# Gate rows in spaced pieces, statistics first, and rows turned ahead of the query product in a two-layer conditioned transformer

**Profile.** The page is one execution under the profiler, slowest core; times in us unless marked ns, Lnnn a source line. Parts: engine busy times, 40 slices in busy tenths (PEclk is TensorE's granted clock), DMA queues, the critical chain, the costliest instruction groups (busy, mean ns, idle before and its releaser), DMA issues.

```text
span 254.4 us, 10119 instructions
## 1 busy us (share of the span) xinstructions
PE 233.3 (92%) x3871; PEld 174.4 (69%) x3871; DVE 167.6 (66%) x519; ACT 158.7 (62%) x396; POOL 154.2 (61%) x173
## 2 busy tenths in 40 slices
PE   5899799969999995699999999988988999999995
PEld 5676587767877863476667777856655567777775
DVE  7898797987989995245556656367879355563102
ACT  5469777856777758176444566797886575554340
POOL 4486756584775868235765567998786535553310
PEclk9999999999999999599999999999999999999999
DMA  6933434234246389033122212100000035323112
GB/s 200 327 108 95 129 114 120 92 109 129 94 129 221 106 202 206 13 96 109 46 82 82 69 56 82 41 3 6 1 3 3 0 92 159 119 94 117 41 44 82
DMA packets 25468, 24.32 MB, mean 96 GB/s; under 512 B 2656, under 2 KB 19808, under 8 KB 25312
## 3 DMA queue, kind: packets, MB, share of 16 engines
q1 hardware_dynamic: 24576, 21.70, 28.6%
q10 hardware_dynamic: 864, 2.24, 2.8%
HBM read 14.63 MB, written 7.73 MB: 88 GB/s over the span
## 4 chain that ended last, share of the span: by engine, by line
PE 61%; issue 9%; DVE 8%; POOL 7%; DMA 5%; SPq 5%; ACT 2%; DVEq 1%; POOLq 1%; ACTq 1%
PE y_trio L1338 15%; PE pair L1126 8%; PE bank L1126 4%; PE bank L1204 4%; PE y_trio L1126 4%; PE pair L1174 3%; PE bank L1094 3%; POOL h L386 3%; PE y_trio L1186 3%; PE bank L1345 3%; PE y_trio L1225 3%; PE bank L1154 2%; PE pair L1141 2%; POOL rstd L373 2%; DVE stats L565 2%
## 5 line engine op out<-in xcount | busy, mean ns | idle before, releaser
L1338 PEld LDWEIGHTS y_trio<-W,Kx 128*128 128x128 f32 x496 | 57.7, 192 | 6.4 <-issue 6.4
L879 ACT ACTIVATE xhat<-X,shift,rstd 128x128 f32 (+1 forms) x88 | 36.8, 483 | 37.7 <-POOL shift L375 37.7
L1338 PE MATMUL y_trio<-W,Kx 128*128 128x128 f32 x496 | 58.1, 275 | 0.0
L386 POOL TENSOR_TENSOR h<-hA,B 128x512 f32<-128x512 f32 x31 | 32.5, 1047 | 37.4 <-DVE hA L608 25.0
L373 POOL TENSOR_TENSOR rstd<-v_sb,minus_half 128x4 f32<-128x4 f32 x24 | 24.5, 1020 | 13.9 <-DVE v_sb L585 8.0
L1126 PE MATMUL pair<-h,W 128*128 128x512 f32 x62 | 29.8, 598 | 0.0
L394 POOL TENSOR_TENSOR Ss<-Sc,smax 128x512 f32<-128x512 f32 x16 | 16.8, 1050 | 19.3 <-DVE smax L637 19.1
L602 DVE STREAM_TRANSPOSE xT<-xhat 128x512 f32<-128x512 f32 x12 | 8.5, 711 | 25.5 <-ACT xhat L879 25.5
L409 POOL TENSOR_TENSOR yG<-yG,gate 128x512 f32<-128x512 f32 x16 | 20.3, 1269 | 6.9 <-DVE yG L619 5.9
L1204 PE MATMUL bank<-Vx,PT 128*32 128x36 f32 x1024 | 15.3, 202 | 9.0 <-issue 5.0
L1204 PEld LDWEIGHTS bank<-Vx,PT 128*32 128x32 f32 x1024 | 12.4, 110 | 14.3 <-issue 9.3
(11 more groups left out here) (171 smaller groups left out, 508.4 us busy)
## 6 DMA issues: line engine op xcount, KB each, us to landing
turned_scratch<-xT SPq DMA_DIRECT2D x12, 256.0 KB, 2.0
hTs<-turned_scratch SPq DMA_DIRECT2D x48, 64.0 KB, 2.0
values_scratch<-Vs SPq DMA_DIRECT2D x8, 288.0 KB, 2.2
Vx<-values_scratch SPq DMA_DIRECT2D x32, 72.0 KB
gate<-gates_scratch SPq DMA_DIRECT2D x8, 256.0 KB
gate<-gates_scratch SPq DMA_DIRECT2D x4, 512.0 KB, 8.9
out<-X SPq DMA_DIRECT2D x7, 256.0 KB, 2.3
Kx<-Ks SPq DMA_DIRECT2D x24, 64.0 KB, 1.9
```

What stands on the lines that cost most here:

```text
L386: pool.tensor_tensor(by_seq(h[:, p, :]), by_seq(hA[:, p, :]), B[:, seqs(gg)].unsqueeze(2).broadcast_to([P, GB, L]), ALU.add).then_inc(h_re ...
L879: last = act.activation(to, from_, ACT.Identity, bias=shift[:, p, t:t + 1], scale=rstd[:, p, t:t + 1])
L1338: last = pe.matmul(y[t // 2][:, P * t:P * (t + 1)], gT[:, p, n, P * t:P * (t + 1)], w(f"W2_{phase // 2}", n), start=(n == 0), stop=(n == N ...
```

**Timings so far.**

- time, median of three runs: 254.36 us (253.97 to 254.98)
- the profiled execution's own time: 256.31 us
- its span: 254.4 us
- PE busy: 233.3 us, 92%
- VectorE, ScalarE, GpSimd busy: 66%, 62%, 61%
- chain that ended last: PE 61%, issue 9%, DVE 8%, POOL 7%, DMA 5%, SPq 5%
- DMA share of 95 to 99 us, and of 99 to 104 us: 1.05, 0.51
- landing of the four gate transfers: 6.1 to 11.7 us, median 8.9

**Task.**

```python
# layer 0; shift, scale and gate come from silu(cond) @ Wt + bt
h = layernorm(x, g1, be1) * (1.0 + scale_msa) + shift_msa
x = x + gate_msa * attention(h, Wqkv, bqkv, Wproj, bproj)       # 16 heads of 8
h = layernorm(x, g2, be2) * (1.0 + scale_mlp) + shift_mlp
x = x + gate_mlp * (gelu(h @ W1 + b1) @ W2 + b2)
# layer 1
h = film(rmsnorm(x, norm1_w), cond, film1_w, film1_b)
x = x + softmax((h @ q_w + q_b) @ (h @ k_w + k_b).T * D ** -0.5) @ (h @ v_w + v_b) @ proj_w + proj_b
h = film(rmsnorm(x, norm2_w), cond, film2_w, film2_b)
x = x + gelu(h @ mlp_w1 + mlp_b1) @ mlp_w2 + mlp_b2
```

**Change tried.** The gates of the layer-0 MLP are spread group by group: four transfers of 64 KB for group 0 at the old place, groups 1 and 2 behind the two last weigh products of the attention, and group n + 3 behind the n-th exchange; GpSimd waits for the pieces that it needs. In the MLP steps VectorE takes the statistics ahead of the turn and aggregates ahead of the modulation, and GpSimd takes the power ahead of the shift. In the layer-1 attention TensorE turns the rows, and waits for what the values product needs, ahead of the query product.

```diff
-            for b in range(TB):
-                sp.dma_start(gate[L * b:L * (b + 1), 1, :, :].rearrange("p t d -> p (t d)"),
-                             gates_d[b, 1, :, :].rearrange("t d -> (t d)").unsqueeze(0)
-                             .broadcast_to([L, NT * D])).then_inc(gates_in[1], 16)
+            def spread_gates1(n):
+                wait(sp, gates_in[1], 16 * TB * n)
+                for b in range(TB):
+                    sp.dma_start(gate[L * b:L * (b + 1), 1, x_group(n), :].rearrange("p t d -> p (t d)"),
+                                 gates_d[b, 1, x_group(n), :].rearrange("t d -> (t d)").unsqueeze(0)
+                                 .broadcast_to([L, GN])).then_inc(gates_in[1], 16)
+            spread_gates1(0)
+            sp.wait_ge(pv_done, 2 * NG - 1)
+            spread_gates1(1)
+            sp.wait_ge(pv_done, 2 * NG)
+            spread_gates1(2)
...
             for n in range(7):
                 exchange(NG + 3 + n, 1)
+                if n < NG - 3:
+                    spread_gates1(n + 3)
...
# GpSimd, mlp step
+                    if phase == 1:
+                        power(gg + 3, 1 - p)
+                    elif known(g, 0, 5):
+                        power(gg + 3, 1 - p, NG)
                     if first:
                         add_shift(gg + 2, p, phase, g)
                     elif not (isinstance(g, int) and g == 1) and (phase == 1 or g < NG - 1):
                         add_shift(gg + 1, 1 - p, phase, g - 1)
                     if phase == 1:
-                        power(gg + 3, 1 - p)
-                    elif known(g, 0, 5):
-                        power(gg + 3, 1 - p, NG)
-                    if phase == 1:
-                        if isinstance(g, int) and g == 1:
-                            pool.wait_ge(gates_in[1], 16 * TB)
+                        pool.wait_ge(gates_in[1], 16 * TB * g)
                         add_gated(1, g - 1)
...
# VectorE, mlp step
+                    if phase == 1 or g < 5:
+                        row_stats(gg + 3)
+                        dve.wait_ge(stats_done, gg + 4 - skipped)
                     if not first and (phase == 1 or g < 6):
                         turn_rows(gg + 2, p, phase)
                     if phase == 1 or g < 5:
-                        row_stats(gg + 3)
-                        dve.wait_ge(stats_done, gg + 4 - skipped)
+                        aggregate(gg + 3, 1 - p, False, skipped)
                     if not (isinstance(g, int) and g < 2) and (phase == 1 or g < 7):
                         modulate_turned(gg + 1, 1 - p, phase)
-                    if phase == 1 or g < 5:
-                        aggregate(gg + 3, 1 - p, False, skipped)
...
# TensorE, layer-1 attention
                 scores1(g, p)
+                if not first:
+                    rows_T(2 * NG + g + 2, p)
+                    wait_values1(g - 1)
                 if known(g, 0, NG - 1):
                     queries1(g + 1, 1 - p)
                 if not first:
-                    wait_values1(g - 1)
-                    rows_T(2 * NG + g + 2, p)
                     values1(g - 1, 1 - p)
```

**Outcome.** The edit saved 3.2% of the run time.

The change takes 246.57 us (median of four runs, 246.19 to 247.37) against 254.67 us before: the ratio is 0.968, with a 95% interval of 0.9631 to 0.9728. The medians are 8.10 us apart. The profiled execution took 247.37 us, its span is 245.6 us.

The account below looks back on a forecast made before the run. TensorE, busy for 92% of the span, was taken to carry the kernel, so only gaps, slow-clock stretches and waits could be won. 6.4 + 1.3 + 1.3 = 9.0 us, 8.4 kept, gave 246.0 us, range 243.5 to 251.0.

Parts of the forecast that it names:

- small waits: Whole kernel: held back for new small waits, so that 8.4 of the summed 9.0 us were kept; 0.6 us.
- The gap at the gates: Layer-0 gate spreads: with 256 KB in flight the 5.03 us fetch gap and slow clock behind it go; net 6.4 us.
- the clock: Behind the gap at the gates: granted clock of 0.70 over 8 us costs about 2.4 us more, which should go.
- the Gelu: After the gates: about 1 us stays, since the next up product needs the first Gelu, which waits for its table load.
- The layer-0 MLP: MLP-0 steps: statistics and aggregation earlier cut the loop from 7.56 to about 6.1 us, TensorE becomes the limit; about 1.3 us.
- keep the gain at the gates from being lost in this MLP: Layer-0 MLP: the new orders were also to keep the first gain, 6.4 us at the gates, from being lost there.
- The layer-1 attention: Layer-1 attention: turning rows ahead of the 1.12 us query product shortens the loop through hA and h; 1.3 us, VectorE being busy.
- The strongest way to the other side: Gates and MLP: gap is cold code and stays, MLP steps held up 0.4 us each; about 256.5 us; slower 0.03.

**Why the prediction was right in its sum and wrong in one step.**

The forecast was 246.0 us, from 6.4 us at the gates, 1.3 us in the layer-0 MLP and 1.3 us in the layer-1 attention, less 0.6 us for small waits. The time is 246.57 us. The main cause of the gain is that TensorE's instruction fetch no longer waits behind 2 MB of gate rows: a gap of 5.03 us and the slow clock behind it are gone. With the gates spread in pieces and nothing else changed the kernel took 249.0 us, ratio 0.9769 (0.9738 to 0.9801). That the sum came out so close was partly luck. In the profiled executions the gates gave 5.77 us (0.63 less than counted), the layer-0 MLP lost 0.22 us (1.52 less), the layer-1 attention gave 2.43 us (1.13 more), and the 0.6 us held back made up more than half of the 1.02 us still missing.

**The gap at the gates, counted as 6.4 us: the mechanism was right, and it gave 5.77 us.** The reading was that TensorE stood for 5.03 us on "issue" because an instruction fetch queued behind the 2 MB of gate rows. The traces show a packet of 16 KB on the instruction queue: in the kernel before it moves 10.5 us behind the first gate issue, and TensorE goes on 2.6 us behind it. With three quarters of the gate bytes in the first burst it moves after 8.4 us and the gap is 3.05 us; with half, after 5.7 us and the gap is 0.65 us; with pieces of an eighth, as in the change, after 4.7 us and there is none. The gain has three terms, all in the windows between the last weigh product and the first down product: the gap, 5.03 us; the work of the stretch, the same 93 matmuls, which kept TensorE busy for 8.79 us at a mean granted clock of 0.75 and now takes 6.66 us at 1.00, 2.13 us; and the wait for the first Gelu that comes to light when the gap is gone, 1.39 us on the other side. 5.03 + 2.13 - 1.39 = 5.77 us, the difference of that stretch (13.82 to 8.05 us). The forecast had 2.4 us for the clock and 1 us for the Gelu.

The Trainium skill, "Runtime: NRT & Kernel Launch", section "Instruction fetch mechanics", says that the sequencer refills its instruction memory in blocks of 16 KiB over a DMA queue of its own while it executes, and that crossing a block costs little that shows. The trace agrees with the size (18 packets in 0.29 MB, 16 KB each) and, where the gates moved in pieces of 256 KB and no gap showed, with the small cost; behind a burst of 2 MB the crossing cost 5.03 us, and there the measurement decides.

**The layer-0 MLP, counted as 1.3 us: the step that failed.** The claim was that statistics ahead of the turn cut the loop of statistics, power, normalisation and turn from 7.56 to 6.1 us, so that TensorE, at 7.0 us a step, becomes the limit. The stretch from the first to the last down product went from 49.08 to 49.30 us, and with the new orders of VectorE and GpSimd in the MLP steps alone the kernel took 254.92 us, ratio 0.9997 (0.9968 to 1.0026). The forecast followed VectorE's half of this part and put the other half, GpSimd's power ahead of its shift, at nothing without a reason. That order puts the power, 1.0 to 1.5 us, into the path that lets the up product start (down product, its move by VectorE, statistics, turn, aggregation, power, shift, up product), and two steps of 7.5 and 7.7 us, from one up product to the next, remain. With only GpSimd's old order put back in the kernel after, the stretch is 48.03 us, TensorE is busy for 48.02 us of it, and the kernel took 245.7 us. So VectorE's new order is worth 1.06 us (49.09 us with the gates in pieces and all orders old, to 48.03 us), close to the 1.3 us that was counted, and GpSimd's power first takes 1.27 us back.

In the steps with the power first two more things lengthen the path: the power takes 1.51 instead of 1.02 us where it runs beside VectorE's modulation, and VectorE's product of four columns takes 0.99 instead of 0.22 us where it runs beside GpSimd's update of X. Both are gone with GpSimd's old order and VectorE's new one. In the kernel before the product of four columns took 0.82 to 0.91 us in six steps too, beside GpSimd's shift, so that the 1.06 us can hold some of this as well. How much of the 1.27 us and of the 1.06 us is the order as such, and how much these two, was not taken apart. The Trainium skill, "SBUF — State Buffer", section "Who interferes with whom", says that a VectorE instruction with two inputs in SBUF contends with a GpSimd instruction that reads SBUF, and that whoever comes second is held up; the pairs seen here, with 0.99 against 0.22 us and 1.51 against 1.02 us, agree with that.

The forecast also held that the new orders keep the gain at the gates from being lost in this MLP. That was wrong as well: with the gates in pieces and the old orders the stretch is 49.09 us, as long as the 49.08 us with the gap.

**The layer-1 attention, counted as 1.3 us: the mechanism was right, the size was not; it gave 2.43 us.** The rows turned ahead of the query product take that product (1.12 us) out of the loop in which VectorE modulates the turned rows (hA), GpSimd adds the shift (h) and TensorE makes the next query product. The forecast held that VectorE, busy for 22 of 28 us, would keep half of it. It did not: with this order alone changed the stretch fell from 32.82 to 30.40 us and the kernel took 252.36 us, ratio 0.9884 (0.9858 to 0.991). TensorE's idle time in the stretch fell from 3.49 us (32.82 less 29.33 busy) to 1.42 us (30.40 less 28.98), and steps of 3.78 and 3.87 us became steps of 3.60 and 3.36 us. A busy share of 79% was no bound; TensorE's idle time in the stretch, with its waits for h of up to 0.66 us a step, was what to count.

**The strongest way to the other side did not come.** It had the gap stay as cold code and the MLP steps 0.4 us longer each. The gap follows the bytes of the burst, and of the delays in the MLP steps only 0.2 us in all are left over against before. GpSimd does wait for gate pieces in two steps of the change, 0.87 and 1.53 us. But with the new MLP orders alone, where all gates had landed long before, it waits 0.87 and 1.47 us at the same two places, for VectorE; and with GpSimd's shift first and the pieces issued in the same way TensorE hardly idles. So the pieces are not what sets the step.

**What to carry to other kernels.**

A gap of an engine on "issue" in the middle of a run of equal instructions, with the DMA engines full, is worth a look at the instruction queue: if its one packet moves only as the burst ends, spread the burst, and count the slow clock behind the gap as well as the gap. When a step's order is changed, follow the path to the bottleneck's next instruction through every engine whose order changes, not only through the loop that was the longest. A busy share said little here about whether an engine would hold a gain back; the waits of the bottleneck within a step said more.

**What the runs showed of the hardware.**

TensorE goes on 2.6 to 2.9 us behind the moment at which its 16 KB instruction packet moves, in five traces with a gap. With the gates in pieces of 256 KB the packet came, by estimate, 0.7 us ahead of need: it moved at 94.8 us, 2.6 us later is 97.4 us, and the 45th matmul was due at about 98.1 us (the run starts at 97.55, and 44 matmuls took 0.60 us in the kernel before).

The granted clock fell behind the long gaps only. In the kernel before, windows of the stretches behind the gap:

```profile
104.00:108.00 4.00, 3.98 (x31) 2.77 (x32) 1.47 (x3) 0.00 (x0) 1.05 (x1) 0.50 0.01 4
108.00:112.00 4.00, 4.00 (x17) 2.32 (x17) 0.69 (x1) 3.77 (x8) 0.83 (x1) 0.91 0.45 131
```

Behind 5.03 us of idle time the clock was 0.50 for four microseconds, the lower of its two levels (1.2 and 2.4 GHz). Behind a gap of 3.05 us it was 0.61 over the four microseconds from 101 to 105 us; behind gaps of 0.65 and 0.51 us, and behind the 1.39 us of the change, it stayed at 1.00.
